# A first projection that runs two tiles ahead, with row clearing on GpSimd and wider-spaced leftovers in projection two

## The diff under test

TensorE projects two tiles ahead: its turn is `transpose1(t)`, `project0(t+2)`, `transpose0(t+3)`, `project1(t)`. x gets a third buffer, which is `hmean`; the scratch output of `sums`, which lay in `hmean`, moves into the factors' tile, which is laid out as one tensor for it. ScalarE converts the first part of the rows of tile t+2 ahead of `root(t+1)`, and only then copies the scores of tile t-1 and the transposed tile t. VectorE does the first of the three `sums(t+1)` between `norm(t)` and `scale(t)`. The clears of the unused rows before the last tile (one of x, three of `adj`) move from VectorE to GpSimd. In projection two the leftovers of layer 1 are done in three of every four steps (steps 1 to 11).

```diff
@@ -98,7 +98,9 @@
 
         def sem(name):
             return new_sem(tag + name)
-        self.Bj, self.qj, self.rho = sb("Bj", [P, T, H]), sb("qj", [P, T, H]), sb("rho", [P, H, T])
+        self.factors = sb("factors", [P, 3, T * H])
+        self.Bj, self.qj = [self.factors[:, i, :].rearrange("p (t h) -> p t h", h=H) for i in range(2)]
+        self.rho = self.factors[:, 2, :].rearrange("p (h t) -> p h t", h=H)
         self.smax, self.smax_all = sb("smax", [P, H]), sb("smax_all", [P, H])
         (self.smax_ready, self.smax_all_ready, self.args_ready, self.exps_ready, self.rhoT_done, self.rhoT_out,
          self.rho_stored, self.chain) = (
@@ -264,7 +266,7 @@
         w0, w1x = sb("w0", [P, K, D]), sb("w1", [P, K, D + 2 * H])
         w1, w1a = [w1x[:, :, 0:D // 2], w1x[:, :, D // 2 + 2 * H:]], w1x[:, :, D // 2:D // 2 + 2 * H]
         nrow = shared[:, PARTS[0][1]:PARTS[0][1] + D]
-        xin = [sb(f"xin{i}", [P, D]) for i in range(2)]
+        xin = [sb(f"xin{i}", [P, D]) for i in range(2)] + [hmean[:]]
         rows8 = [sb(f"rows8_{i}", [P, NP], U8) for i in range(2)]
         xT = sb("xT", [P, K, P])
         x1 = [sb(f"x1{i}", [P, D]) for i in range(2)]
@@ -276,7 +278,7 @@
         s, st, spacer, mv = sb("s_i", [P, 1]), sb("st", [P, 6]), sb("spacer", [P, 1]), sb("mv", [P, 2])
         ve, sd, rstd = sb("ve", [P, 1]), sb("sd", [P, 1]), sb("rstd", [P, 1])
         bcol = sb("bcol", [P, K])
-        prod = hmean[:].bitcast(U8)
+        prod = F1.factors[:].rearrange("p f n -> p (f n)").bitcast(U8)
 
         tail = hbuf[:, (T - 14) * H * (d + 1):]
         wself, wneigh, w1T = (tiled(tail[:, i * K * D:(i + 1) * K * D]) for i in range(3))
@@ -311,7 +313,7 @@
         x1_stored = [sem(f"x1_stored{i}") for i in range(2)]
         xsum_ready, hmean_done, rstd_ready = sem("xsum_ready"), sem("hmean_done"), sem("rstd_ready")
         ones_set, consts, ident_chain = sem("ones_set"), sem("consts"), sem("ident_chain")
-        rows_in, x_in = [sem(f"rows_in{i}") for i in range(NPART)], [sem(f"x_in{i}") for i in range(2)]
+        rows_in, x_in = [sem(f"rows_in{i}") for i in range(NPART)], [sem(f"x_in{i}") for i in range(3)]
         wself_in, wneigh_in, w1_in, acol_in = sem("wself_in"), sem("wneigh_in"), sem("w1_in"), sem("acol_in")
         x0col_zero, x0col_in, x0_done, x0_in = sem("x0col_zero"), sem("x0col_in"), sem("x0_done"), sem("x0_in")
         w0_done, w0_read, w1T_done, w1T_read = sem("w0_done"), sem("w0_read"), sem("w1T_done"), sem("w1T_read")
@@ -358,8 +360,8 @@
                 sp.dma_start_transpose(cols16[:, :, t * P:(t + 1) * P], rows8[b][:].bitcast(U16)).then_inc(cols_in[b], 16)
 
             def features(t, b):
-                if warm(t):
-                    sp.wait_ge(res_done, t - 1)
+                if t >= 3:
+                    sp.wait_ge(res_done, t - 2)
                 if t == T - 1:
                     sp.wait_ge(last_pad, 1)
                     for lo, hi in ((0, SPLIT), (SPLIT, TAIL)):
@@ -373,11 +375,12 @@
             for i in range(2):
                 sp.dma_start(w1[i], matrix("L1_gnn_W")[:, :, i * D // 2:(i + 1) * D // 2]).then_inc(w1_in, 16)
             features(1, 1)
+            features(2, 2)
             for t in range(1, T):
                 for k in range(NPART):
                     load_rows(t, k)
-                if exists(t + 1):
-                    features(t + 1, (t + 1) % 2)
+                if exists(t + 2):
+                    features(t + 2, (t + 2) % 3)
                 columns(t - 1, (t - 1) % 2)
             columns(T - 1, (T - 1) % 2)
             sp.wait_ge(sum_done, NPART * T)
@@ -415,7 +418,23 @@
                 pool.wait_ge(x1_ready, t + 1)
                 pool.dma_start(x1_t[t], x1[b][:]).then_inc(x1_stored[b], 16)
 
+            def clear_x():
+                pool.wait_ge(res_done, T - 3)
+                pool.wait_ge(ones_set, 1)
+                nc.gpsimd.memset(xin[(T - 1) % 3][96:P, :], 0.0).then_inc(last_pad, 1)
+
+            def clear_rows():
+                for k in range(NPART):
+                    pool.wait_ge(sum_done, NPART * (T - 2) + k + 1)
+                    pool.wait_ge(conv_done, NPART * (T - 2) + k + 1)
+                    pool.wait_ge(last_pad, k + 1)
+                    nc.gpsimd.memset(rows[k][96:P, :], 0).then_inc(last_pad, 1)
+
             for t in range(T):
+                if t == T - 3:
+                    clear_x()
+                if t == T - 2:
+                    clear_rows()
                 late(t, t % 2)
                 if t == 4:
                     nc.gpsimd.memset(h[:, :, :, d:d + 1], 1.0).then_inc(ones_set, 1)
@@ -470,7 +489,7 @@
                 last.then_inc(w1a_done, 1)
 
             def transpose0(t, b):
-                pe.wait_ge(x_in[b], 8 * (t - b) + 16 + (16 if t == T - 1 else 0))
+                pe.wait_ge(x_in[b], 16 * (t // 3) + 16 + (16 if t == T - 1 else 0))
                 if not (t == 0):
                     pe.wait_ge(xT_ready, t)
                 for k in range(K):
@@ -527,12 +546,14 @@
             neighbour_row()
             transpose0(1, 1)
             attention_columns()
+            project0(1)
+            transpose0(2, 2)
             for t in range(T):
                 transpose1(t, t % 2)
-                if exists(t + 1):
-                    project0(t + 1)
                 if exists(t + 2):
-                    transpose0(t + 2, t % 2)
+                    project0(t + 2)
+                if exists(t + 3):
+                    transpose0(t + 3, t % 3)
                 project1(t)
 
             F.turn(pe)
@@ -609,19 +630,20 @@
             act.wait_ge(w1a_done, 1)
             nc.scalar.copy(w1a.rearrange("p k (i h) -> p k h i", h=H),
                            p_w1a.rearrange("p k (h i) -> p k h i", h=H)).then_inc(w1a_ready, 1)
-            turned1(0)
             turned0(2)
-            for t in range(1, T):
-                root(t)
+            for t in range(T):
+                if exists(t + 2):
+                    convert(t + 2, t % 2, 0)
                 if exists(t + 1):
-                    convert(t + 1, (t + 1) % 2, 0)
-                projected(t - 1)
+                    root(t + 1)
+                if t > 0:
+                    projected(t - 1)
                 turned1(t)
-                if exists(t + 1):
-                    convert(t + 1, (t + 1) % 2, 1)
-                    convert(t + 1, (t + 1) % 2, 2)
                 if exists(t + 2):
-                    turned0(t + 2)
+                    convert(t + 2, t % 2, 1)
+                    convert(t + 2, t % 2, 2)
+                if exists(t + 3):
+                    turned0(t + 3)
             projected(T - 1)
 
             F.turned(act)
@@ -652,10 +674,6 @@
                 nc.vector.scalar_tensor_tensor(
                     out=prod[:, 0:width], in0=rows[k], scalar=1.0, in1=x0row[:, lo:lo + width],
                     op0=ALU.mult, op1=ALU.mult, accum_out=s2[b][:, k:k + 1]).then_inc(sum_done, 1)
-                if t == T - 2:
-                    dve.wait_ge(sum_done, NPART * t + k + 1)
-                    dve.wait_ge(conv_done, NPART * t + k + 1)
-                    nc.vector.memset(rows[k][96:P, :], 0).then_inc(last_pad, 1)
 
             def norm(t, b):
                 link = Chain(dve, chain, 2, t)
@@ -678,7 +696,7 @@
                 nc.vector.scalar_tensor_tensor(out=res[:], in0=nrow, scalar=s[:], in1=p_y[:],
                                                op0=ALU.mult, op1=ALU.add).then_inc(y_read, 1)
                 dve.wait_ge(y_read, t + 1)
-                nc.vector.scalar_tensor_tensor(out=res[:], in0=res[:], scalar=0.0, in1=xin[b][:],
+                nc.vector.scalar_tensor_tensor(out=res[:], in0=res[:], scalar=0.0, in1=xin[t % 3][:],
                                                op0=ALU.max, op1=ALU.add).then_inc(res_done, 1)
                 dve.wait_ge(res_done, t + 1)
                 link(nc.vector.bn_stats(st[:], res[:]))
@@ -712,11 +730,11 @@
             nc.vector.tensor_copy(nrow, p_rho[:]).then_inc(nrow_ready, 1)
             for t in range(T):
                 norm(t, t % 2)
+                if exists(t + 1):
+                    sums(t + 1, (t + 1) % 2, 0)
                 scale(t, t % 2)
-                if t == T - 3:
-                    nc.vector.memset(xin[1][96:P, :], 0.0).then_inc(last_pad, 1)
                 if exists(t + 1):
-                    for k in range(NPART):
+                    for k in range(1, NPART):
                         sums(t + 1, (t + 1) % 2, k)
             dve.wait_ge(x1T_ready, T)
             nc.vector.reduce_sum(xsum[:], xs[:], AX.X).then_inc(xsum_ready, 1)
@@ -966,13 +984,13 @@
                 copy_h(t - 1, 1 - b)
             if t == 0:
                 self.layer1.vector_denominators(dve, att, NCH - 1, AT1[-1], SIZE1[-1])
-            n = AT1[-1] + (t - 1) // 3
+            n = AT1[-1] + (t - 1) // 4
             if t > 0 and n < T:
-                if t % 3 == 1:
+                if t % 4 == 1:
```

(4 more changed lines are left out.)

## The program it belongs to

```python
# layer 0: u = relu(x @ w_self.T + s * sum(w_neigh)), s = adj @ x[:, 0] (0 where a row of adj is empty)
adj_f = adj_matrix.astype(node_feats.dtype)
s = adj_f @ node_feats[:, 0]
s = jnp.where(jnp.sum(adj_matrix, axis=1) > 0, s, jnp.zeros_like(s))
neigh_term = s[:, None] * jnp.sum(w_neigh, axis=1)[None, :]
x = _layernorm(x + jax.nn.relu(node_feats @ w_self.T + neigh_term))
# layer 1: 4 heads, h = x @ W, scores si, sj; softmax of leakyrelu(si + sj) masked by adj; attn @ h; elu
x = _layernorm(x + _L1_gnn_ref(x, adj, L1_gnn_W, L1_gnn_a))
# layer 2: 8 heads, g = h @ W_lin.T, attention masked by adj, no elu
x = _layernorm(x + _L2_gnn_ref(x, adj, L2_gnn_W_lin, L2_gnn_attn_w))
# layer 3: mean over neighbours, two projections, one combining matrix, relu
x = _layernorm(x + _L3_gnn_ref(x, adj, ...))
```

## Baseline

| what | value |
|---|---|
| time, median of 3 runs | 2421.03 us (2418.46 to 2424.09) |
| profiled execution, own time | 2425.3 us |
| span of its profile | 2423.5 us |
| PE (TensorE matmul) busy | 2369.8 us, 98% |
| DVE (VectorE) busy | 1835.4 us, 76% |
| ACT (ScalarE) busy | 650.4 us, 27% |
| POOL (GpSimd) busy | 98.2 us, 4% |
| granted TensorE clock, mean | 0.994 |

### One profiled run, no edit

The page is one execution under the profiler, slowest core; times in us unless marked ns, Lnnn a source line. Parts: engine busy times, 40 slices in busy tenths (PEclk is TensorE's granted clock), DMA queues, the critical chain, the costliest instruction groups (busy, mean ns, idle before and its releaser), DMA issues.

```text
span 2423.5 us, 43105 instructions
## 1 busy us (share of the span) xinstructions
PE 2369.8 (98%) x18673; PEld 1479.7 (61%) x18673; DVE 1835.4 (76%) x2246; ACT 650.4 (27%) x1804; POOL 98.2 (4%) x142
## 2 busy tenths in 40 slices
PE   8998999999999999899999999999999999999998
PEld 6665699999999984433333333333333444587786
DVE  6888488889899989799999999999999711111322
ACT  4666511222223332160100000222210311233333
POOL 0000000000000000000000000000000210000000
PEclk9999999999999999999999999999999999999999
DMA  8999410110101113200100001111220533111221
GB/s 251 315 317 287 130 33 19 36 39 29 40 32 39 42 60 100 96 16 23 28 25 22 23 23 40 55 62 62 74 73 17 177 143 91 57 52 52 73 84 61
DMA packets 148992, 193.65 MB, mean 80 GB/s; under 512 B 83984, under 2 KB 86472, under 8 KB 148419
## 3 DMA queue, kind: packets, MB, share of 16 engines
q1 hardware_dynamic: 118819, 151.30, 20.6%
q10 hardware_dynamic: 25824, 25.96, 3.4%
q0 software_dynamic: 4160, 13.63, 1.5%
HBM read 131.65 MB, written 48.13 MB: 74 GB/s over the span
## 4 chain that ended last, share of the span: by engine, by line
PE 55%; DVE 1%; DMA 1%; issue 0%; ACT 0%; POOL 0%; ACTq 0%; SPq 0%; POOLq 0%; DVEq 0%; PEldq 0%
PE a_acc L1413 36%; PE a_acc L1468 9%; PE a_acc L1455 4%; PE a_pz L1468 3%; PE a_pz L1438 3%; PE a_acc L1428 0%; DVE a_st L1348 0%; DMA l_zres<-z 0%; DMA out_dram<-l_zres 0%; DVE a_wgt L1345 0%; DMA hbuf<-x 0%; DVE l_zres L1375 0%; DVE shared L1378 0%; DVE l_st L1381 0%; DVE a_wgt L1321 0%
## 5 line engine op out<-in xcount | busy, mean ns | idle before, releaser
L1413 PE MATMUL a_acc<-a_wgt,hbuf 128*32 128x416 f32 x9984 | 874.1, 513 | 5.4 <-DVE a_wgt L1321 5.4
L1413 PEld LDWEIGHTS a_acc<-a_wgt,hbuf 128*32 128x32 f32 x9984 | 300.0, 110 | 579.6 <-issue 573.4
L1085 PE MATMUL a_acc<-hbuf,a_wgt 128*128 128x129 f32 x5408 | 605.8, 275 | 2.0 <-DVE a_wgt L1052 2.0
L1085 PEld LDWEIGHTS a_acc<-hbuf,a_wgt 128*128 128x128 f32 x5408 | 605.6, 192 | 2.4 <-DVE a_wgt L1052 2.4
L1052 DVE SCALAR_TENSOR_TENSOR a_wgt<-shared,f_qj,adjT 128x512 f32<-128x512 f32 (+1 forms) x728 | 505.5, 711 | 60.1 <-PE a_acc L1085 6.0
L1321 DVE SCALAR_TENSOR_TENSOR a_wgt<-shared,f_qj,adjT 128x1664 f32<-128x1664 f32 x208 | 400.5, 1945 | 17.6 <-PE a_acc L1413 1.5
L1321 DVE SCALAR_TENSOR_TENSOR a_wgt<-a_rho_b,f_qj,adjT 128x1664 f32<-128x1664 f32 x208 | 400.3, 1944 | 17.2 <-PE a_acc L1413 1.7
L1468 PE MATMUL a_acc<-l_parts,l_cols 128*128 128x512 f32 x1040 | 256.7, 396 | 4.7 <-DVE shared L1375 1.8
L1468 PEld LDWEIGHTS a_acc<-l_parts,l_cols 128*128 128x128 f32 x1040 | 195.5, 189 | 54.2 <-issue 4.1
L1375 DVE SCALAR_TENSOR_TENSOR l_zres<-a_acc,l_rdeg,l_zres 128x512 f32<-128x512 f32 x10 | 7.5, 751 | 213.5 <-PEq L1472 205.1
L1586 ACT CAST l_cols<-adjT 128x512 fp32r<-128x512 uint8 (+1 forms) x208 | 112.2, 541 | 207.3 <-PE a_acc L1468 108.7
(11 more groups left out here) (198 smaller groups left out, 1560.4 us busy)
## 6 DMA issues: line engine op xcount, KB each, us to landing
shared<-in_adj_dram SPq DMA_DIRECT2D x25, 556.0 KB
l_rest<-in_adj_dram SPq DMA_DIRECT2D x25, 556.0 KB
l_rest<-in_adj_dram SPq DMA_DIRECT2D x25, 551.5 KB
shared<-x SPq DMA_DIRECT2D x39, 256.0 KB, 2.7
x<-l_x POOLq DMA_DIRECT2D x26, 256.0 KB, 4.0
a_xin<-x ACTq DMA_DIRECT2D x26, 256.0 KB, 2.7
x<-a_xin ACTq DMA_DIRECT2D x26, 256.0 KB, 2.0
p_xin<-x SPq DMA_DIRECT2D x26, 256.0 KB, 2.7
```

The lines of the kernel that those rows point to most:

```text
L1085: last = nc.tensor.matmul(bank[m][:, (i - i0) * (d + 1):(i - i0 + 1) * (d + 1)], wgt[n % W][:, i * P:(i + 1) * P], h[:, j, head, :], start ...
L1413: last = nc.tensor.matmul(acc[u % 2][k][32 * g:32 * g + 32, :].rearrange("p (t c) -> p t c", c=32), weights[k], streams[:, :, 32 * g:32 * ...
```

## Forecast, written ahead of the run

The prediction saw nearly every first-stage resource close to the 8.37 us tile step, so only latencies could be hidden. It summed 5 + 2 - 4 + 4.8 to about 7 us, forecasting 2414 us, range 2404 to 2426.

## On the chip

Change in run time: -0.39%.

The changed kernel takes 2411.37 us (median of 7 runs, 2409.91 to 2413.88), the one before 2421.03 (2418.46 to 2424.09). The ratio is 0.9961, with a 95% interval of 0.9951 to 0.9971: between 7 and 12 us are gone. The profiled execution of after has a span of 2410.8 us, 12.7 us less than that of before.

A forecast was written before the change was run, and what follows sets the result against it.

The forecast's parts named there:

- The wait for the root, 0.15 to 0.25 us a tile: First stage: of VectorE's 0.27 us wait for ScalarE's root, 0.15 to 0.25 us a tile goes, 5 us on 24 tiles.
- TensorE's floor of 8.05 us: First stage: TensorE's own 0.33 us of idleness in the 8.37 us tile step sets a floor of about 8.05 us.
- DMA as a brake: First stage: rows must land in about 6.6 us from never-idle DMA engines, holding the gain to 0.15 to 0.25 us.
- The danger that the forecast named: First stage: conversion ahead of the root waits for late rows; some 20 tiles lose 0.5 us each, 2428 us with drain.
- The clears, 2 us gained: First stage's end: three 0.98 us clears leave VectorE; GpSimd's clears delay the last loads, so half stays, 2 us.
- The drain, 4 us lost: First stage's end: ScalarE copies behind the next root, so last second projections end later, half a tile, 4 us.
- Projection two, 4.8 us gained: Projection two: one more step between elu and next mean covers VectorE's 2.39 and 2.38 us waits, 4.8 us gone.

## Afterwards

### Why the forecast of 2414 us came out at 2411

The forecast was a gain of about 7 us, made of four terms: 5 us from hiding the wait for ScalarE's root in the first stage, 2 us from taking the clears off VectorE, 4 us lost to a longer drain of the stage, and 4.8 us from two waits in projection two. The time and the direction came out within the range, 2411.37 us for 2421.03. The terms as written add up to 7.8 us, which gives 2413 us and not 2414. The first term was less than half of what it should have been, and the second had the wrong sign. That the total came so near is partly luck: the first term was some 7 us too small (24 tiles at the measured 0.51 us are 12.3), and the clears and the drain together some 4 us too favourable. In the two traces the kernel won 10.7 us over 21 tiles of the first stage and 0.5 in its last three, lost 5.2 in the drain, and won 5.2 in projection two and 1.6 in attention 1, whose code is the same.

**The main cause.** VectorE's chain set the step of the first stage. The change lays a sum that does not depend on the root into the hand-over to ScalarE and back. The regular step fell from 8.37 to 7.82 us; with some longer steps in both kernels that made 10.7 us over 21 tiles, 0.51 us a tile. With the orders of VectorE and ScalarE put back (all three sums behind the scaling, the root ahead of the conversion) and TensorE still two tiles ahead, the step was 8.36 us and the kernel took 2424.4 us: the lead shortens nothing by itself. With the early sum alone, in the kernel before, the step was 9.11 us and the kernel took 2440.8 us: without the lead, ScalarE's conversions wait for the tile that VectorE now finishes later, and VectorE stood 1.19 us a tile for their count of neighbours. In that trace `norm` read the first projection some 0.4 us after it was done, so by an estimate the step would have been about 8.7 us even with the count in time: TensorE's lead is needed too, though no run gave ScalarE's lead without it. The gain in the first stage needs both parts, and with either alone the kernel is slower than before. VectorE's and ScalarE's orders were not put back apart; that the gain lies in VectorE's own hand-over is read from its rows, as follows.

**The wait for the root, 0.15 to 0.25 us a tile: mis-sized, it was 0.55.** The forecast took the idle time that the row of the reciprocal shows, 0.27 us, as all that could go. The hand-over was longer than its idle time. Before, the reciprocal started 0.42 us behind the start of the last operation of `norm` (126.62 and 126.20 us); only 0.27 of it counts as idle. That last operation in the timeline of before:

```profile
126.20 0.15 DVE L687 TENSOR_SCALAR l_ve<-l_mv 128x1 f32<-128x1 f32 x1
```

After, the sum starts 0.08 us behind that operation, 0.34 us sooner. Another 0.18 us come from what stands behind the sum: the reciprocal does not depend on it and starts 1.24 us after it, while a second sum, which waits for the first, starts 1.42 us after it. Together that is 0.52 of the 0.55 us. The Trainium skill's page "VectorE: DVE Perf Modes", section "The DRAIN you can't avoid", reports eight copies that took the same time with a semaphore after each as with one after the last only. The 1.42 and 1.24 us here are not that experiment, since the second operation differs, but the trace does not show the wait to be free; for this kernel the measured distances decide.

**TensorE's floor of 8.05 us: wrong.** The forecast subtracted the idle 0.33 us from the step. With the same matmuls the step of after is 7.82 us, and TensorE's busy time is all of it (40.00 of 40 us from 60 to 100 us). The `project1` of before, then of after:

```profile
131.79 3.67 PE L509 MATMUL l_ph<-l_w,l_x1T 128*128 128x264 f32 x16
```

```profile
106.62 3.67 PE L528 MATMUL l_ph<-l_w,l_x1T 128*128 128x264 f32 x16
```

Before, `transpose1` started 4.00 us after `project1` (131.79 and 135.79 us); after, 3.52 us (106.62 and 110.14 us). So a gap that shows as 0.33 us idle cost 0.48 us, as matmuls that follow at once overlap the end of those before. The Trainium skill says in "Perfetto Trace Analysis", section "Identifying the Most-Contended Engine", that the matmul busy share is no good measure of how close a kernel is to the roofline, as matmuls are pipelined. The trace agrees that the share misjudges the room: 38.4 of 40 us were busy before, 0.33 us a tile idle, and the step shrank by 0.55 us. What is left is little: after, over the four steps from 47 to 79 us, `project0` started 1.10 us and then 1.07 us behind the start of VectorE's read that frees its bank, so TensorE's own step is only about 0.01 us shorter than VectorE's. By this estimate a still shorter chain on VectorE would gain almost nothing unless TensorE does less; no run tried it.

**DMA as a brake: did not come.** The forecast held the gain down since the DMA engines were never idle. They moved 338 GB/s after where it was 318, at nearly the same busy share. A busy share of one says that something is always on its way, and not that the engines are full. The danger that the forecast named, a conversion ahead of the root that waits for late rows, did come in part. ScalarE's waits for the first part of the rows from 60 to 205 us of after (total, times, longest):

```profile
ACT l_rows L586 <- DMA shared<-in_adj_dram: 34.0, 18, 3.4
```

It cost little, as these rows are those of a tile further ahead: the reciprocal has no wait for the root in that stretch, VectorE's own waits for rows and for their conversion add up to 0.8 us, and the regular step is 7.82 us.

**The clears, 2 us gained: wrong, they gained nothing.** Before, the last two steps took 12.71 and 9.01 us, 5.0 us above two regular ones. After, the last three took 11.35, 9.08 and 9.13 us, 6.1 us above three regular ones. With the orders of VectorE and ScalarE put back and the clears still on GpSimd, the last two took 9.74 and 11.99 us, again 5.0 us above two regular ones: clearing on GpSimd gains nothing there either. In after VectorE no longer clears, but it waits: 3.34 us for the first rows of tile 24, whose load stands on SyncE behind that of the last x, which waits for GpSimd's clear of x, which GpSimd does only behind the store of a normed tile; then 0.71, 1.00 and 1.20 us for the rows of the last tile, which wait for the clears of `adj` rows. The forecast saw the delay of the last rows and not that the last x, loaded a tile earlier now, holds up rows as well. The waits are read from the trace; no run moved the clears alone.

**The drain, 4 us lost: right in mechanism, 5.2 us in size.** ScalarE's copy of tile 24 stood behind the root of tile 25, TensorE waited 4.92 us for it and came back at half the granted clock, which made 6.29 us out of 3.77. With that one copy moved ahead of the root, the stretch from the last `scale` to attention 1 fell from 40.9 to 36.7 us, near the 35.7 of before. The kernel took 2410.3 us, only 1 us less and within the uncertainty. In its profile 1.7 of the 4.2 us went where attention 1 started at the lower clock, and 1.7 more in layer 3; whether its other executions lost the same is not shown.

**Projection two, 4.8 us gained: right.** The two waits for ScalarE's scaled tile, 2.39 and 2.38 us, were gone, and the stretch fell from 106.6 to 101.4 us. With the leftovers of layer 1 put back into steps 1 to 9 the waits returned and the kernel took 2418.4 us.

**What is not explained to the last microsecond.** The two profiled spans differ by 12.7 us and the medians by 9.7: the profiled execution of before lay 4.3 us above its median (2425.3 us) and that of after 1.2 us (2412.55). Of the 12.7, 1.6 us lie in attention 1, whose code is the same; before it began at a granted clock of 0.73 (285 to 290 us), after at 1.00. Single executions of one kernel lie up to 8 us apart, so a profile carries a few microseconds that are not the change's.

### What to carry to other kernels

Where an engine hands a small value to another and takes it back, put an independent instruction of its own into the gap, and price it from the start of the last instruction before the gap to the start of the first one behind it, not by the idle column. Then follow the tile round all engines: an operation that comes earlier on one engine puts another one later, and the gain is there only if every engine that the delayed result feeds is a tile ahead. A lead has a price at the end of the stage, and work that moves to another engine waits for all that stands ahead of it in that engine's order.

### What the runs showed of the hardware that was not expected

- After a wait of 4.92 us TensorE came back at a granted clock of 0.50, and 16 matmuls then took 6.29 us instead of 3.77. In the run with the copy ahead of the root the lower clock did not come in the drain, but after an earlier wait of 3.50 us (16 matmuls in 6.69 us from 222.1 us) and at the start of attention 1 (0.66 from 275 to 280 us). The drain of before has it too, behind waits of 1.42 and 1.23 us: 0.50 from 254 to 256 us, and 16 matmuls in 5.46 us.
- DMA engines that showed a busy share of 1.07 at 318 GB/s moved 338 GB/s at 1.08 when the step was shorter.
- Matmuls whose neighbours follow at once take less time than the busy time of the same matmuls with a short gap suggests: the same four groups fit into 7.82 us, after 8.03 us of busy time in a step of 8.37 (38.36 of 40 us).
